# Feed-forward of an attention kernel rebuilt in joint items, with normalising on ScalarE and x kept on the chip

**Profile.** How to read it: one execution, slowest core, us unless ns; L and a number is a source line. 1 busy time by engine, 2 the same in 40 slices (tenths; PEclk the granted TensorE clock), 3 DMA queues, 4 the chain that set the end, 5 groups by cost and what they waited for, 6 DMA issues and landing times.

```text
span 3315.6 us, 64203 instructions
## 1 busy us (share of the span) xinstructions
PE 3048.0 (92%) x22756; PEld 1572.7 (47%) x22756; DVE 2704.6 (82%) x5007; ACT 2374.7 (72%) x4380; POOL 1560.4 (47%) x2175
## 2 busy tenths in 40 slices
PE   2996888988869999999999999999999999999997
PEld 1664555655524444444444444444444444444443
DVE  7557999999957888888888888888888888888883
ACT  1441222222208999999999999999999999999997
POOL 3435777777733444444444444444444444444443
PEclk7998999999969999999999999999999999999999
DMA  4771000000040111111111111111111111111110
GB/s 137 224 238 45 0 0 0 0 0 0 0 129 25 39 27 27 40 27 27 38 35 31 36 39 30 31 44 30 30 42 33 31 40 35 31 36 39 30 32 30
DMA packets 127622, 141.48 MB, mean 43 GB/s; under 512 B 22528, under 2 KB 106624, under 8 KB 127360
## 3 DMA queue, kind: packets, MB, share of 16 engines
q1 hardware_dynamic: 127360, 138.03, 15.0%
HBM read 86.84 MB, written 50.33 MB: 41 GB/s over the span
## 4 chain that ended last, share of the span: by engine, by line
PE 54%; ACT 15%; SPq 1%; issue 1%; DMA 0%; DVE 0%; POOL 0%; POOLq 0%; ACTq 0%
PE ps_s L1122 13%; PE ps_e L1142 13%; PE ps_o L1176 12%; PE ps_e L1149 8%; ACT probs L1235 7%; ACT ps_e L1240 5%; ACT held L1246 4%; PE ps_s L1157 3%; PE ps_o L1182 2%; PE ps_o L1179 2%; SPq L903 0%; SPq L932 0%; DVE negmax L1036 0%; DMA v<-v_rows 0%; DMA qT<-nrows 0%
## 5 line engine op out<-in xcount | busy, mean ns | idle before, releaser
L1036 DVE TENSOR_REDUCE negmax<-ps_s 128x1 f32<-128x512 f32 (+3 forms) x2560 | 1426.8, 599 | 263.4 <-PE ps_s L1122 254.1
L987 POOL TENSOR_TENSOR masked<-probs,causal 128x256 f32<-128x256 f32 x1024 | 741.3, 726 | 1272.3 <-ACT probs L1235 730.6
L1235 ACT ACTIVATE probs<-ps_e 128x768 f32<-128x768 f32 (+1 forms) x1536 | 1159.1, 773 | 34.3 <-PE ps_e L1142 16.4
L1122 PE MATMUL ps_s<-kT,qT 96*128 96x512 bf16 (+3 forms) x2560 | 836.9, 355 | 22.9 <-DMA v<-v_rows 16.1
L1240 ACT ACTIVATE ps_e<-ps_e 128x640 f32<-128x640 f32 (+7 forms) x1024 | 700.1, 684 | 132.0 <-PE ps_e L1149 124.9
L1142 PE MATMUL ps_e<-qT,kT 99*128 99x512 bf16 (+3 forms) x3392 | 735.2, 306 | 47.2 <-ACT probs L1235 42.6
L1176 PE MATMUL ps_o<-probs,v 128*32 128x384 f32 (+3 forms) x6912 | 600.8, 411 | 0.0
L1046 DVE TENSOR_SCALAR held<-ps_s 128x512 f32<-128x512 f32 (+3 forms) x768 | 463.6, 617 | 135.2 <-ACT held L1246 79.4
L1149 PE MATMUL ps_e<-kT,qT 99*128 99x512 bf16 (+3 forms) x1728 | 445.6, 324 | 12.8 <-ACT ps_e L1240 2.7
L1142 PEld LDWEIGHTS ps_e<-qT,kT 99*128 99x128 bf16 x3392 | 256.2, 98 | 374.1 <-ACT probs L1235 227.8
L1122 PEld LDWEIGHTS ps_s<-kT,qT 96*128 96x128 bf16 x2560 | 242.2, 97 | 366.2 <-DVE negmax L1036 176.1
(11 more groups left out here) (132 smaller groups left out, 3179.8 us busy)
## 6 DMA issues: line engine op xcount, KB each, us to landing
qk_parts<-parts SPq DMA_DIRECT2D x96, 256.0 KB, 3.7
qT<-qk_parts SPq DMA_DIRECT2D x384, 64.0 KB, 2.7
kT<-qk_parts SPq DMA_DIRECT2D x384, 64.0 KB, 2.8
v_rows<-vout SPq DMA_DIRECT2D x16, 1024.0 KB, 5.1
v<-v_rows SPq DMA_DIRECT2D x64, 256.0 KB, 3.1
xg<-in_L_attn_content_dram SPq DMA_DIRECT2D x4, 2048.0 KB, 17.7
x_again<-in_L_attn_content_dram SPq DMA_DIRECT2D x4, 2048.0 KB, 16.2
out_dram<-xg SPq DMA_DIRECT2D x64, 128.0 KB, 2.9
```

The costliest lines, as they stand in the source:

```text
L987: pool.tensor_tensor(masked[:, p % MBUF, r], probs_of(m, p)[:, at, :].unsqueeze(1).to_broadcast([P, 2, P]), causal[:], ALU.mult).then_inc( ...
L1036: dve.tensor_reduce(negmax[:, n, key // TPB, q:q + 1], bank_of("scan", k, 0)[:, 0:tiles * P], AX.X, ALU.max, negate=True).then_inc(max_rea ...
L1122: pe.matmul(bank[:, 0:tiles * P], qT[n][0:PR, q * P:(q + 1) * P], kT[n][0:PR, key * P:(key + tiles) * P], start=True, stop=True).then_inc( ...
L1235: act.activation(probs_of(n, p)[:, first:last, :].rearrange("p t q -> p (t q)"), bank[:, 0:(last - first) * P], ACT.Exp).then_inc(exp_read ...
```

**Old kernel.**

- median of three: 3316.68 us (3316.29 to 3317.76)
- profiled execution: 3317.28 us, span 3315.6 us, mean granted clock 0.972
- busy over the span: PE 92%, DVE 82%, ACT 72%, POOL 47%
- feed-forward: 263.0 us (first DVE operation) to 947.4 us (last)
- 600 to 700 us of it, busy: PE 88.23, DVE 95.51, ACT 23.05, POOL 73.69 us, granted clock 0.95
- silu of the gate (ACT, 128x704): 757 ns
- GpSimd's multiplication at 128x256: 621 ns
- x_again loads: 4 of 2048 KB, issued from 953.99 us

**Computes.**

```
x: (4, 2048, 256) f32, 16 heads of 16; ffn width 704; fp4 blocks of 16
xn = layernorm(x)
s  = (softmax(Q K^T / 4) with the part above the diagonal set to 0 afterwards) V     # Q, K, V = xn Wq, xn Wk, xn Wv
fp4_linear(a, w) = quant_dequant(a) @ quant_dequant(w)^T
quant_dequant: scale = max|block| / 6; each value to the nearest of 0 .5 1 1.5 2 3 4 6 (with sign), times scale
g  = silu(fp4_linear(silu(fp4_linear(xn, w_gate)) * fp4_linear(xn, w_up), w_down))
out = x + s * g
```

**Patch.** The feed-forward works in items. Item n holds the 256 normalised values of tile n and the 704 hidden values of tile n-3, side by side, so that each quantising operation covers 960 values. ScalarE normalises and, from the PSUM result, writes the gate to a buffer `gate` of its own; VectorE adds and subtracts the half steps; GpSimd only scales down and up. The eight turned blocks are copied by one instruction. All loops of this stage are written out. x stays in `xg`, the second load is gone, and earlier stages use `gate` as scratch.

```diff
@@ -63,8 +63,7 @@
         GU = FFC * D
         WIDE = 2 * GU + DC * FF
         raw = sb("w_raw", [P, WIDE], F32)
-        v = sb("w_v", [P, WIDE], F32)
-        magic = sb("w_magic", [P, WIDE], F32)
+        v, magic = t["gate"][:, 0:WIDE], t["gate"][:, WIDE:2 * WIDE]
...
-        xn = sb("xn", [P, 2, TG * D], F32)
+        xn = t["gate"][:, 0:2 * TG * D].rearrange("p (a n) -> p a n", a=2)
...
-        rest = sb("rest", [P, 2, DC * W], F32)
+        rest = t["gate"][:, 2 * TG * D:2 * TG * D + 2 * DC * W].rearrange("p (a n) -> p a n", a=2)
...
+        AHEAD = 3
+        ITEMS = T + AHEAD
+        WIDE = D + FF
+        NX, NW = D // QB, WIDE // QB
+        raw = sb("f_raw", [P, 2, WIDE], F32)
         gate_out = sb("f_gate_out", [P, 2, FF], F32)
-        h = sb("f_h", [P, 2, FF], F32)
-        hmagic = sb("f_hmagic", [P, 2, FF], F32)
-        hsc = sb("f_hsc", [P, 2, 3, NH], F32)
-        hq = sb("f_hq", [P, 2, FF], F32)
-        hqT = sb("f_hqT", [P, 2, FFC, P], F32)
-        g_out = sb("f_g_out", [P, 2, D], F32)
+        v = sb("f_v", [P, 2, WIDE], F32)
+        magic = sb("f_magic", [P, WIDE], F32)
+        most = sb("f_most", [P, NW], F32)
+        scale = sb("f_scale", [P, 3, NW], F32)
+        inverse = sb("f_inverse", [P, 2, NW], F32)
+        q = sb("f_q", [P, 2, WIDE], F32)
+        qT = sb("f_qT", [P, 2, DC + FFC, P], F32)
...
-        ps_x = ctx.enter_context(nc.psum_tensor("ps_fx", [P, 512], F32))
-        ps_h = ctx.enter_context(nc.psum_tensor("ps_fh", [P, 8 * P], F32))
-        ps_o = ctx.enter_context(nc.psum_tensor("ps_fo", [P, 512], F32))
...
+        def has_x(n):
+            return n < T
+        def has_h(n):
+            return n >= AHEAD
+        def cols(n):
+            return slice(0 if has_x(n) else D, WIDE if has_h(n) else D)
+        def blocks(n):
+            return slice(0 if has_x(n) else NX, NW if has_h(n) else NX)
         block = ctx.enter_context(nc.Block())
         @block.vector
         def _(dve):
+            def hidden(n):
+                tile = n - AHEAD
+                dve.wait_ge(gate_silu, tile + 1)
+                dve.wait_ge(products, 2 * tile + 2)
+                wait(dve, v_ready, n - 1)
+                dve.tensor_tensor(raw[:, n % 2, D:WIDE].rearrange("p (a n) -> p a n", a=2), ps_up[:, :, 0:HALF],
+                                  gate_out[:, tile % 2].rearrange("p (a n) -> p a n", a=2), ALU.mult).then_inc(h_ready, 1)
+            def maxima(n):
+                wait(dve, xn_ready, min(n + 1, T))
+                wait(dve, h_ready, n + 1 - AHEAD)
+                wait(dve, scale_step, NS * n)
+                dve.tensor_reduce(most[:, blocks(n)], split_blocks(raw[:, n % 2, cols(n)]), AX.X, ALU.max,
+                                  apply_absolute_value=True).then_inc(scale_step, 1)
+            def scales(n):
+                dve.wait_ge(scale_step, NS * n + 1)
+                wait(dve, q_ready, n - 2)
+                dve.tensor_scalar(scale[:, n % 3, blocks(n)], most[:, blocks(n)], 1.0 / 6.0, SCALE_FLOOR,
+                                  ALU.mult, ALU.max).then_inc(scale_step, 1)
+            def inverses(n):
+                dve.wait_ge(scale_step, NS * n + 2)
+                wait(dve, v_ready, n - 1)
+                dve.reciprocal(inverse[:, n % 2, blocks(n)], scale[:, n % 3, blocks(n)]).then_inc(scale_step, 1)
+            def ties(n):
+                dve.wait_ge(scale_step, NS * n + 3)
+                dve.tensor_scalar(inverse[:, n % 2, blocks(n)], inverse[:, n % 2, blocks(n)], TIES_DOWN, None,
+                                  ALU.mult).then_inc(scale_step, 1)
+            def exponent(n):
+                dve.wait_ge(v_ready, n + 1)
+                wait(dve, round_step, NR * n)
+                dve.tensor_scalar(magic[:, cols(n)].bitcast(I32), v[:, n % 2, cols(n)].bitcast(I32), EXPONENT, None,
+                                  ALU.bitwise_and).then_inc(round_step, 1)
+            def half_steps(n):
+                dve.wait_ge(round_step, NR * n + 1)
+                dve.tensor_scalar(magic[:, cols(n)], magic[:, cols(n)], 1.0, HALF_STEP, ALU.max, ALU.mult).then_inc(round_step, 1)
+            def add(n):
+                dve.wait_ge(round_step, NR * n + 2)
+                dve.tensor_tensor(v[:, n % 2, cols(n)], v[:, n % 2, cols(n)], magic[:, cols(n)], ALU.add).then_inc(round_step, 1)
+            def subtract(n):
+                dve.wait_ge(round_step, NR * n + 3)
+                dve.tensor_tensor(v[:, n % 2, cols(n)], v[:, n % 2, cols(n)], magic[:, cols(n)], ALU.subtract).then_inc(round_step, 1)
+            dve.memset(ps_t[FFR:P, (DC + FFC - 1) * P:], 0.0).then_inc(pad_zeroed, 1)
+            for n in range(ITEMS + 1):
+                now, before = n < ITEMS, n > 0
+                if now and has_h(n):
+                    hidden(n)
+                if before:
+                    exponent(n - 1)
+                if now:
+                    maxima(n)
+                if before:
+                    half_steps(n - 1)
+                if now:
+                    scales(n)
+                if before:
+                    add(n - 1)
+                if now:
+                    inverses(n)
+                if before:
+                    subtract(n - 1)
+                if now:
+                    ties(n)
         @block.gpsimd
         def _(pool):
+            def scale_down(n):
+                pool.wait_ge(scale_step, NS * n + NS)
+                wait(pool, q_ready, n - 1)
+                pool.tensor_tensor(split_blocks(v[:, n % 2, cols(n)]), split_blocks(raw[:, n % 2, cols(n)]),
+                                   per_block(inverse[:, n % 2, blocks(n)]), ALU.mult).then_inc(v_ready, 1)
+            def scale_up(n):
+                pool.wait_ge(round_step, NR * n + NR)
+                wait(pool, turned, n - 1)
+                pool.tensor_tensor(split_blocks(q[:, n % 2, cols(n)]), split_blocks(v[:, n % 2, cols(n)]),
+                                   per_block(scale[:, n % 3, blocks(n)]), ALU.mult).then_inc(q_ready, 1)
+            for n in range(ITEMS + 1):
+                if n < ITEMS:
+                    scale_down(n)
+                if n > 0:
+                    scale_up(n - 1)
         @block.tensor
         def _(pe):
+            def turn(n):
+                pe.wait_ge(q_ready, n + 1)
+                wait(pe, copied, n)
+                chunks = [c for c in range(DC + FFC) if (has_x(n) if c < DC else has_h(n))]
+                for c in chunks:
+                    rows = P if c < DC + FFC - 1 else FFR
+                    last = pe.transpose(ps_t[0:rows, c * P:(c + 1) * P], q[:, n % 2, c * P:c * P + rows], t["ident"][:])
+                last.then_inc(turned, 1)
+            def gate_up(n):
+                pe.wait_ge(copied, n + 1)
+                wait(pe, gate_silu, n)
+                wait(pe, h_ready, n)
                 for w, ps in enumerate((ps_gate, ps_up)):
                     for a in range(2):
                         for c in range(DC):
+                            last = pe.matmul(ps[:, a, 0:HALF], qT[:, n % 2, c, :],
                                              t["w_in"][:, c, (2 * w + a) * HALF:(2 * w + a + 1) * HALF],
                                              start=(c == 0), stop=(c == DC - 1))
+                    last.then_inc(products, 1)
+            def down(n):
+                tile = n - AHEAD
+                pe.wait_ge(copied, n + 1)
+                wait(pe, out_silu, tile - 1)
                 for c in range(FFC):
                     rows = P if c < FFC - 1 else FFR
+                    last = pe.matmul(ps_o[:, tile % 2, 0:D], qT[0:rows, n % 2, DC + c, :], t["w_out"][0:rows, c, :],
                                      start=(c == 0), stop=(c == FFC - 1))
                 last.then_inc(out_done, 1)
+            pe.wait_ge(pad_zeroed, 1)
+            for n in range(ITEMS + 1):
+                if n < ITEMS:
+                    turn(n)
+                if n > AHEAD:
+                    down(n - 1)
+                if has_x(n):
+                    gate_up(n)
         @block.scalar
         def _(act):
+            def normalise(n):
+                wait(act, v_ready, n - 1)
+                act.activation(raw[:, n % 2, 0:D], t["xg"][:, n * D:(n + 1) * D], ACT.Identity, bias=t["shift"][:, n:n + 1],
+                               scale=t["rstd"][:, n:n + 1]).then_inc(xn_ready, 1)
+            def copy(n):
+                act.wait_ge(turned, n + 1)
+                if n >= 2 and has_x(n - 2):
+                    act.wait_ge(products, 2 * (n - 2) + 2)
+                wait(act, out_done, n - 1 - AHEAD)
+                chunks = slice(0 if has_x(n) else DC, DC + FFC if has_h(n) else DC)
+                act.activation(qT[:, n % 2, chunks, :],
+                               ps_t[:, chunks.start * P:chunks.stop * P].rearrange("p (c n) -> p c n", n=P), ACT.Copy).then_inc(copied, 1)
+            def gate(tile):
+                act.wait_ge(products, 2 * tile + 1)
```

(144 more changed lines are left out.)

**Forecast.** The order was to bind: a closed chain of 16.7 us an item, plus 2.6 for the low clock, 19.3; 61 items and 75 us for the ends give 1252 us against 684, +568. Predicted 3870 us, between 3715 and 4050.

**After the run.** Change in run time: +13.6%.

| | before | after |
|---|---|---|
| median | 3317.22 us | 3766.95 us |
| ratio | | 1.1356 (95%: 1.1336 to 1.1375) |
| feed-forward, from its first VectorE operation to GpSimd's first of attention | 263.0 to 947.8: 684.8 us | 263.8 to 1402.2: 1138.4 us |
| attention, from there to the end of the span | 2367.8 us | 2362.6 us |
| mean granted clock of the span | 0.972 | 0.92 |

The change made the kernel slower by 449.7 us. The stages of the two profiled executions account for all but 0.5 of it: 453.6 us lost in the feed-forward, 5.2 gained in attention, 0.8 before the stage.

What follows compares the result with a forecast made beforehand.

Steps and rivals of the forecast that it cites:

- The main cause: Feed-forward: the maximum of item n waits for normalise(n), issued behind gate(n-2); one closed chain per item, TensorE idle some 8 us.
- The links: Feed-forward chain per item: GpSimd multiplications, transposes, down and gate products, silu, normalise, VectorE's operations; with hand-overs 16.7 us.
- The clock: TensorE after idling: bursts start at clock 0.50 and rise midway, adding about 2.6 us, 19.3 us an item.
- The ends: Start and end of the feed-forward, outside the 61 full items: 75 us of the 1252 us forecast.
- The x load: Start of attention: with this load gone, the second head's transfers land some 5 us earlier.
- The strongest other way: Feed-forward: normalise is early enough, the chain is cut, an item takes 10.0 us, whole 3287 us; faster given 0.03.

**Why the prediction was right.**

The forecast was 3870 us, between 3715 and 4050, slower; measured were 3766.95 us, slower by 13.6%.

**The main cause was named: the order on ScalarE.** The prediction said that the maximum of item n waits for a normalise that ScalarE issues only behind the gate of item n-2, and that this closes one chain through GpSimd, TensorE, ScalarE and VectorE per item. In the trace the maximum waited 564 us for the normalising in 63 waits. With normalise moved to the head of ScalarE's step, and nothing else touched, the kernel took 3241.4 us: of the 3767, 525.5 us hang on this order. An item fell from 17.88 to 9.24 us, with TensorE 94% busy.

**The links were right, their sum a little large.** I added up 16.7 us for the chain at TensorE's full clock; with extra matmuls that kept the clock up it measured 15.95. GpSimd's two multiplications took 1.82 us each as taken from the slope, the maximum 1.15. Most of the difference lies in VectorE's operations: I had summed them to 4.99 us, and from the first one's start to the last one's end they took 4.46, since each starts before the recorded end of the former. Silu and normalising were the other way, 1.27 us to the start of the maximum instead of 1.15.

**The clock was priced a third too high.** I had 2.6 us an item for bursts that begin at the low clock. It measured 17.88 - 15.95 = 1.93 us, so this term and the chain, 0.67 and 0.75 us too large, share the error of an item about evenly: with the clock held at 1.00 the kernel took 3658.7 us, 108 less. The clock comes back at a different point in each of four successive items (17.30 to 18.87 us), and I had priced all by one point in the down product. The Trainium skill, "TensorE: Matmul & The Clock Gate", section "Loop structure matters more than you think", has it that the loop nest decides whether matmuls stay warm, and that they run cold after a long wait; its example is a wait for DMA. The trace agrees for a wait on other engines: after 7.14 us of idle the turn begins at a clock of 0.50 and takes 1.97 us, and 1.09 where the clock was held at 1.00.

**The ends were over-priced.** 61 full items at 19.3 us and 75 for the ends made 1252 us; the stage took 1138, which is 61 times 17.88 = 1091 and some 48 for the ends. So of the 114 us too many 87 came from the item and 27 from the ends.

**The x load was right.** I expected 5 us from the second head's transfers landing sooner; attention became 5.2 us shorter. In the trace before, TensorE stood idle for 6.21 us until a transfer landed that was issued behind the x load, 40 us into attention; after the change no wait at that place is longer than 0.6 us. That was read from the two traces and not isolated in a run.

**The strongest other way did not happen, and was too dear.** I had 10.0 us an item and 3287 us for the case that nothing closes the chain. With the 75 us that I had for the ends, 61 items at 10.0 make 3313 us; 3287 has only 49 for them, which I did not say. With the chain cut the kernel took 3241 us, from 9.24 us an item and 50 for the ends. TensorE needs 8.65 us an item where I had about 9, and VectorE is busy for 5.8 where I had about 8. What sets the 9.24 is, by the timeline, neither of them alone but a second ring, 18.47 us over two items: the up product, VectorE's operations behind it, GpSimd's two multiplications, the turn and the products of the item after next. I had not looked for a ring over more than one item, and no run cut it. So the rest of the change is worth about 78 us against the kernel before, 71 of them in the feed-forward (613.6 against 684.8 us): per item VectorE is busy for 5.8 us instead of 9.9 and GpSimd for 3.6 instead of 7.7. Which part of it gives how much was not tried.

**What to carry to other kernels.**

When work is moved to an engine, write down what stands ahead of it in that engine's program order, and follow that one back through every wait: if the path returns to the same operation one step earlier, no step can be shorter than the sum of its links, whatever the busy shares; if it returns k steps earlier, divide the sum by k. The largest of these sums is the period, if no engine needs more by itself: here 17.88 us for the ring over one item and, once that was cut, by the timeline 9.24 for one over two. An operation that depends on nothing late belongs at the head of the step. In a profile the sign is a stage in which every engine is busy for 15 to 60% and the releasers of the big waits form a ring; price the ring at the clock that TensorE has after its idle time, not at that of the dense kernel.

**What the runs showed of the hardware.**

**A waiting VectorE operation shows as a long one.** The exponent step (L519, 960 values) took 2.26 us in the changed kernel, started as GpSimd began a multiplication of 1.82 us, and 0.65 us with normalise moved to the head of ScalarE's step, where GpSimd was idle. The first two rows are of the changed kernel, the third of the one with normalise first:

```profile
713.62 1.82 POOL L570 TENSOR_TENSOR f_q<-f_v,f_scale 128x960 f32<-128x960 f32 x1
713.69 2.26 DVE L519 TENSOR_SCALAR f_magic<-f_v 128x960 int32<-128x960 int32 x1 [1.14 <-POOL f_v L563]
```

```profile
711.14 0.65 DVE L519 TENSOR_SCALAR f_magic<-f_v 128x960 int32<-128x960 int32 x1
```

GpSimd's multiplication had 1.75 us left when the operation began; with 0.65 for a run of its own that makes 2.40, and 2.26 were measured: it waited for nearly all of the multiplication. The Trainium skill, "SBUF — State Buffer", section "Who interferes with whom", says that a tensor_scalar can enter modes that use the port pair shared with GpSimd, and that whoever issues first keeps the pair for the whole instruction while the other blocks fully; these rows agree. The kernel before shows the same: a VectorE operation on 16 values (L504) took 1424 ns on average over 600 to 900 us, and 0.17 us at the start of the stage, when GpSimd was idle. With three others (L500, L493, L538: 981, 814 and 812 ns, against 0.17, 0.41 and 0.29 us with GpSimd idle) that is 3.0 of the 9.9 us for which VectorE was busy in a tile. So a part of VectorE's 95% was waiting, which my prediction did not say.

**Shortening a chain can cost clock.** With GpSimd's order swapped (scaling up before scaling down) an item lost 1.88 us of chain and gained 0.7 us of low clock: the down product's matmuls took 566 ns on average against 499. A gain that is worked out at one clock holds only if the clock stays: with TensorE filled by extra matmuls, two runs came within 0.06 us an item of the sums.
